# Products of zeros beside the edge passes, and a propagation loop with eight kept blocks, three turn banks and written-out steps

**Profiler page.** One profiled execution on the slowest core, in us unless ns is written; L12 is line 12 of the kernel. 1 busy time (PEld: TensorE's weight loads), 2 busy tenths in 40 slices (PEclk: granted clock), 3 DMA queues, 4 the chain that ended last, 5 costly groups with the idle time before them and its releaser, 6 DMA issues.

```text
span 4648.7 us, 81580 instructions
## 1 busy us (share of the span) xinstructions
PE 3242.7 (70%) x20011; PEld 2161.2 (46%) x20012; DVE 2832.8 (61%) x10579; ACT 935.9 (20%) x3266; POOL 3035.8 (65%) x3058
## 2 busy tenths in 40 slices
PE   1231007888887999999878876788868778656665
PEld 1230003444444333333366665666656666545554
DVE  7962009999997111111278886788877888755554
ACT  0000002334332000000022222222222222211221
POOL 2788776656557888850067774677756777557776
PEclk9999999999997999999889996899887999855555
DMA  4411113333337999999522223222232222311112
GB/s 145 107 34 16 9 32 92 82 81 87 81 83 177 357 361 345 361 351 365 218 65 63 61 63 42 65 61 63 62 43 64 63 62 62 43 26 28 28 28 30
DMA packets 293569, 511.60 MB, mean 110 GB/s; under 512 B 169174, under 2 KB 207203, under 8 KB 291962
## 3 DMA queue, kind: packets, MB, share of 16 engines
q1 hardware_dynamic: 118407, 353.77, 21.5%
q0 software_dynamic: 92160, 115.72, 14.3%
q10 hardware_dynamic: 82800, 40.01, 3.0%
HBM read 449.40 MB, written 58.97 MB: 109 GB/s over the span
## 4 chain that ended last, share of the span: by engine, by line
POOL 41%; PE 25%; issue 18%; DVE 9%; DMA 4%; DVEq 2%; ACT 1%; SPq 1%; POOLq 0%; ACTq 0%
POOL arena L761 31%; PE ps L1484 23%; POOL rows_dst L746 10%; DVE arena L1069 3%; DMA arena<-table,arena 1%; DVE arena L1071 1%; DMA arena<-rows_dst 1%; PE ps L1662 1%; DVEq L496 1%; DMA arena<-in_edge_attr_dram 1%; DVE arena L1087 1%; PE ps L1624 1%; DVEq L1069 0%; ACT arena L1420 0%; ACT arena L1367 0%
## 5 line engine op out<-in xcount | busy, mean ns | idle before, releaser
L761 POOL DMA_INDIRECT arena<-table,arena x2080 | 2037.1, 979 | 1274.2 <-issue 620.5
L1484 PE MATMUL ps<-arena 128*128 128x96 f32 (+3 forms) x9176 | 1481.2, 337 | 609.2 <-DVE arena L1105 249.8
L1484 PEld LDWEIGHTS ps<-arena 128*128 128x128 f32 (+3 forms) x9176 | 1023.3, 196 | 1035.8 <-issue 662.9
L1484 PE MATMUL ps<-arena,nodes 125*64 125x500 f32 (+3 forms) x3504 | 703.7, 543 | 41.7 <-DVEq L1178 16.3
L746 POOL DMA_INDIRECT rows_dst<-stage,arena x400 | 484.5, 1211 | 197.4 <-issue 121.6
L1087 DVE TENSOR_SCALAR arena<-iota_row_b,arena 128x128 f32<-128x128 bf16 x2080 | 582.1, 297 | 0.0
L719 POOL DMA_INDIRECT rows_src<-stage,stage_at x400 | 483.8, 1210 | 117.3 <-issue 110.8
L1099 DVE TENSOR_TENSOR arena<-ps,arena 128x256 f32<-128x256 f32 x416 | 176.5, 424 | 528.1 <-DMA arena<-table,arena 511.7
L1484 PEld LDWEIGHTS ps<-arena,nodes 125*64 125x64 f32 (+1 forms) x3504 | 266.6, 137 | 435.4 <-issue 411.2
L1086 DVE TENSOR_SCALAR arena<-iota_row_b,arena 128x128 bf16<-128x128 bf16 x1664 | 456.4, 276 | 2.6 <-DVE arena L1240 0.7
L1069 DVE TENSOR_SCALAR arena<-iota_row_b,arena 128x128 bf16<-128x128 bf16 x1716 | 445.2, 322 | 0.0
(11 more groups left out here) (281 smaller groups left out, 3580.3 us busy)
## 6 DMA issues: line engine op xcount, KB each, us to landing
arena<-dense SPq DMA_DIRECT2D x360, 750.0 KB, 7.5
dense<-arena ACTq DMA_DIRECT2D x150, 250.0 KB
arena<-table,arena POOLq DMA_INDIRECT x2080
arena<-rows_dst SPq DMA_DIRECT2D x208, 96.0 KB
arena<-pair_rows SPq DMA_DIRECT2D x12, 976.6 KB
arena<-dense SPq DMA_DIRECT2D x6, 1750.0 KB
rows_dst<-stage,arena POOLq DMA_INDIRECT x400
rows_src<-stage,stage_at POOLq DMA_INDIRECT x400
```

The costliest lines, as they stand in the source:

```text
L761: nc.gpsimd.indirect_dma_start(rows[:, u, k, 0:width], None, frm, bass.IndirectOffsetOnAxis(ap=p[:, c, j, c_other:c_other + 1].bitcast(I32 ...
L1484: return nc.tensor.matmul(to, lhsT, rhs, start=start, stop=stop, skip_group_check=True)
```

**Old kernel.**

- time, median of 3: 4650.81 us (4643.96 to 4651.84)
- profiled execution, its own time: 4650.57 us
- span of the profiled execution: 4648.7 us
- TensorE matmul busy: 3242.7 us, 70%
- VectorE busy: 2832.8 us, 61%
- GpSimd busy: 3035.8 us, 65%
- ScalarE busy: 935.9 us, 20%
- mean granted TensorE clock: 0.879
- chain that ended last: POOL 41%, PE 25%, issue 18%, DVE 9%

**Computes.**

```python
def step(h, _):                      # layer 1, K = 10 times
    agg = jax.ops.segment_sum(h[s] * wn[:, None], d, num_segments=n)
    return ((1.0 - ALPHA) * agg + ALPHA * feat_0, None)
...
for l in range(3):                   # layer 2
    hx = h @ W_node[l]
    ef = jax.nn.relu(edge_attr @ W_e1[l] + b_e1[l]) @ W_e2[l] + b_e2[l]
    xi, xj = hx[dst], hx[src]
    att_in = jnp.concatenate([xi, xj, edge_attr], axis=-1)
    a = jax.nn.sigmoid(jax.nn.relu(att_in @ Wa1[l] + ba1[l]) @ Wa2[l] + ba2[l])
    out = jax.ops.segment_sum(a * (xj + ef), dst, num_segments=n) + bias[l]
    ...                              # layer norm, ReLU, residual
...
e = jnp.concatenate((x_i, x_j - x_i), axis=1)      # layer 3
h = jnp.einsum('ec,oc->eo', e, W)
...                                  # batch norm, h * sigmoid(h)
x_out = jax.ops.segment_sum(h, row, num_segments=x_bk_c.shape[0])
```

**Patch.** Three things. In an attention unit TensorE carries out ten, in a unit of the last pass eighteen additional bf16 products of a 128x128 block of zeros with 128x512 zeros, which are added to the bank of the last node blocks; half of them stand before the sum of the messages and half behind it. Propagation keeps eight blocks of a group instead of seven and streams 17 in slots of 3, 3, 3, 3, 2 and 3 blocks; the last slot lies in memory that VectorE's t1 used. The turned sums alternate between three banks, each turn's transposes are written behind products of the following group, a step begins before the last two groups of h are ready, and the ten steps are written out for TensorE where a hardware loop stood.

```diff
@@ -65,10 +65,14 @@
 EV = 2
 EO = 4
 DB0 = 6
-NR = 7
-GB = 3
-NG = (HI - NR) // GB
-assert NR + NG * GB == HI
+NR = 8
+GROUPS = (3, 3, 3, 3, 2, 3)
+NG = len(GROUPS)
+GROUP_AT = [NR + sum(GROUPS[:g]) for g in range(NG)]
+assert NR + sum(GROUPS) == HI and GROUPS[-1] * CW <= HI * D
+LATE_G = min(g for g in range(NG) if GROUP_AT[g] + GROUPS[g] > (CG - 2) * CB)
+TURN_BANK = (6, 7, 5)
+assert NR <= (CG - 2) * CB
 GR, GC, GP = 4, EJ // 4, 32
 CHUNKS = [4] + [8] * 12
 CHUNK_AT = [sum(CHUNKS[:c]) for c in range(len(CHUNKS))]
@@ -314,7 +318,9 @@
         kept = carve([128, CG - 1, NR, CW])
         kept_last = carve([128, HI, LO])
         slots_from = used[0]
-        slots = carve([128, NG, GB, CW])
+        slots = [carve([128, n, CW]) for n in GROUPS[:-1]]
+        slots.append(nodes[:, 3, 0:GROUPS[-1] * CW].rearrange("p (b w) -> p b w", w=CW))
+        kept_sums = carve([LO, CB, D])
         oT = carve([128, 2, CW])
         oT_last = carve([128, LO])
 
@@ -450,6 +456,7 @@
         ev_out = [sem(f"ev_out{g}") for g in range(EO)]
         kept_in = sem("kept_in")
         layer1_start = sem("layer1_start")
+        last_slot_free = sem("last_slot_free")
         slot_in = [sem(f"slot_in{g}") for g in range(NG)]
         slot_used = sem("slot_used")
         group_done = sem("group_done")
@@ -648,7 +655,9 @@
                 with sp.Fori(0, CG - 1) as c:
                     for g in range(NG):
                         sp.wait_ge(slot_used, (s * (CG - 1) + c) * NG + (g + 1))
-                        sp.dma_start(slots[:, g], dense[bass.ds(c, 1), :, NR + g * GB:NR + (g + 1) * GB, :].rearrange(
+                        if g == NG - 1:
+                            sp.wait_ge(last_slot_free, 1)
+                        sp.dma_start(slots[g], dense[bass.ds(c, 1), :, GROUP_AT[g]:GROUP_AT[g] + GROUPS[g], :].rearrange(
                             "o p b w -> (o p) b w")).then_inc(slot_in[g], 16)
             for l in range(LAYERS):
                 sp.wait_ge(acc_done, l + EP_L2)
@@ -1178,27 +1187,29 @@
             v.sem_inc(h_ready, CG)
             nc.vector.tensor_scalar(fs[:], hs[:], ALPHA, None, ALU.mult)
             link(nc.vector.scalar_tensor_tensor(xs[:], t1[:], ALPHA, xs[:], ALU.mult, ALU.add))
+            v.sem_inc(last_slot_free, 1)
             start = done[0]
 
-            def next_h(n, first, count, h, h_next):
+            def next_h(n, bank, first, count, h, h_next):
 
                 bl = bass.ds(first, count)
-                sums = ps[0:LO, 7, 0:count * 2 * D].rearrange("p (k c) -> p k c", k=count)
+                sums = ps[0:LO, bank, 0:count * 2 * D].rearrange("p (k c) -> p k c", k=count)
                 v.wait_ge(turned, n + 3)
                 nc.vector.tensor_tensor(t2[:, bl, :], h[:, bl, :], sums[:, :, 0:D], ALU.add).then_inc(dve_step, 1)
                 v.wait_ge(dve_step, n * 2 + (start + 1))
                 nc.vector.tensor_tensor(t2[:, bl, :], t2[:, bl, :], sums[:, :, D:2 * D], ALU.add).then_inc(turned_read, 1)
                 v.wait_ge(turned_read, n + 2)
-                nc.vector.tensor_tensor(t1[:, bl, :], t2[:, bl, :], keep[:, bl].unsqueeze(2).to_broadcast([LO, count, D]),
+                nc.vector.tensor_tensor(kept_sums[:, 0:count, :], t2[:, bl, :], keep[:, bl].unsqueeze(2).to_broadcast([LO, count, D]),
                                         ALU.mult).then_inc(dve_step, 1)
                 v.wait_ge(dve_step, n * 2 + (start + 2))
-                nc.vector.tensor_tensor(h_next[:, bl, :], t1[:, bl, :], fs[:, bl, :], ALU.add).then_inc(h_ready, 1)
+                nc.vector.tensor_tensor(h_next[:, bl, :], kept_sums[:, 0:count, :], fs[:, bl, :], ALU.add).then_inc(h_ready, 1)
 
             with v.Fori(0, STEPS // 2) as s2:
                 for half, (h, h_next) in enumerate(((hs, hs2), (hs2, hs))):
-                    with v.Fori(0, CG - 1) as c:
-                        next_h((s2 * 2 + half) * CG + c, c * CB, CB, h, h_next)
-                    next_h((s2 * 2 + half) * CG + (CG - 1), (CG - 1) * CB, 1, h, h_next)
+                    with v.Fori(0, (CG - 1) // 2) as i:
+                        for p in range(2):
+                            next_h((s2 * 2 + half) * CG + i * 2 + p, TURN_BANK[p], (i * 2 + p) * CB, CB, h, h_next)
+                    next_h((s2 * 2 + half) * CG + (CG - 1), TURN_BANK[2], (CG - 1) * CB, 1, h, h_next)
             done[0] += 2 * STEPS * CG
             v.wait_ge(h_ready, CG * (STEPS + 1))
 
@@ -1572,6 +1583,11 @@
                     ins = mm(ps[:, b, :], zeros_b[:, 0:128], zeros_b[:], stop=False)
                 return ins
 
+            def add_zeros(count):
+
+                for _ in range(count):
+                    mm(ps[:, FB, :], zeros_b[:, 0:128], zeros_b[:], start=False, stop=False)
+
             def finish_pass():
                 mm(ps[:, FB, :], zeros_b[:, 0:128], zeros_b[:], start=False).then_inc(acc_done, 1)
 
@@ -1654,43 +1670,41 @@
 
                 return mm(ps[half * D:(half + 1) * D, bank, 0:width], h[:, b, :], bin_, start=first, stop=last)
 
-            def turn(n, frm, count):
+            def turn(n, bank, frm, count):
 
                 pe.wait_ge(oT_ready, n + 1)
-                pe.wait_ge(turned_read, n + 1)
+                pe.wait_ge(turned_read, n)
                 for k in range(count):
-                    ins = nc.tensor.transpose(ps[0:LO, 7, k * 128:(k + 1) * 128], frm[:, k * LO:(k + 1) * LO], ident[:])
+                    ins = nc.tensor.transpose(ps[0:LO, bank, k * 128:(k + 1) * 128], frm[:, k * LO:(k + 1) * LO], ident[:])
                 ins.then_inc(turned, 1)
 
-            with pe.Fori(0, STEPS // 2) as s2:
-                for half, h in enumerate((hs, hs2)):
-                    s = s2 * 2 + half
-                    with pe.Fori(0, (CG - 1) // 2) as i:
-                        for p in range(2):
-                            c = i * 2 + p
-                            flat_kept = kept.rearrange("p c b w -> p (c b w)")
-
-                            def kept_bin(b):
-                                return flat_kept[0:LO, bass.ds(c * (NR * CW) + b * CW, CW)]
-                            if p == 0:
-                                pe.wait_ge(h_ready, (s + 1) * CG)
-                            for g in range(NG):
-                                pe.wait_ge(slot_in[g], (s * (CG - 1) + c + 1) * 16)
-                                for j in range(GB):
-                                    b = NR + g * GB + j
-
-                                    if b < 2 * NR:
-                                        times(p, h, b - NR, kept_bin(b - NR), CW, 0, b == NR, False)
-                                    ins = times(p, h, b, slots[0:LO, g, j, :], CW, 1 if b < 2 * NR else b % 2,
-                                                b == NR, b >= HI - 2)
-                                ins.then_inc(slot_used, 1)
-                                if p == 1 and g == 1:
-                                    turn(s * CG + c - 1, oT[:, 0, :], CB)
-                        turn(s * CG + i * 2 + 1, oT[:, 1, :], CB)
-                    for b in range(HI):
-                        ins = times(2, h, b, kept_last[0:LO, b, :], LO, b % 2, b < 2, b >= HI - 2)
-                    ins.then_inc(group_done, 1)
-                    turn(s * CG + (CG - 1), oT_last, 1)
+            for s in range(STEPS):
+                h = (hs, hs2)[s % 2]
+                for c in range(CG - 1):
+                    if c == 0:
+                        pe.wait_ge(h_ready, (s + 1) * CG - 2)
+                    for g in range(NG):
+                        if c == 0 and g == LATE_G:
+                            pe.wait_ge(h_ready, (s + 1) * CG)
+                        pe.wait_ge(slot_in[g], (s * (CG - 1) + c + 1) * 16)
+                        for j in range(GROUPS[g]):
+                            b = GROUP_AT[g] + j
+
+                            if b < 2 * NR:
+                                times(c % 2, h, b - NR, kept[0:LO, c, b - NR, :], CW, 0, b == NR, False)
+                            ins = times(c % 2, h, b, slots[g][0:LO, j, :], CW, 1 if b < 2 * NR else b % 2,
+                                        b == NR, b >= HI - 2)
+                        ins.then_inc(slot_used, 1)
+                        if g == 0 and c == 0 and s:
+                            turn(s * CG - 1, TURN_BANK[2], oT_last, 1)
+                        if g == 1 and c:
+                            turn(s * CG + c - 1, TURN_BANK[(c - 1) % 2], oT[:, (c - 1) % 2, :], CB)
+                for b in range(HI):
+                    if b == HI // 2:
+                        turn(s * CG + (CG - 2), TURN_BANK[1], oT[:, 1, :], CB)
+                    ins = times(2, h, b, kept_last[0:LO, b, :], LO, b % 2, b < 2, b >= HI - 2)
+                ins.then_inc(group_done, 1)
+            turn(STEPS * CG - 1, TURN_BANK[2], oT_last, 1)
             pe.wait_ge(turned_read, CG * STEPS + 1)
 
             def project(ph, w, width):
@@ -1758,8 +1772,10 @@
                     ins.then_inc(lin_ready, 1)
```

(4 more changed lines are left out.)

**Outcome.** About level: a run takes 0.4% less time than it did.

The changed kernel takes 4630.64 us (median of 8 runs) against 4649.62 us for the kernel before, a ratio of 0.996 with a 95% interval of 0.9949 to 0.9971: about 19 us or 0.4% faster. The prediction was 4965 us.

What follows compares the result with a forecast made beforehand. Propagation was taken as bound by TensorE, the four gathering passes by GpSimd until the zeros put TensorE ahead. 4650 - 40 (propagation) + 280 (attention) + 75 (last pass) gave about 4965 us, range 4870 to 5060.

Steps and rivals of the forecast that it cites:

- the forecast's 355 us: Cost of the zeros in attention and the last pass: plus 280 us and plus 75 us.
- the cost in attention: Three attention layers: ten added products make TensorE's unit 5.9 us against GpSimd's 5.01, plus 280 us.
- the cost in the last pass: Last pass: eighteen added products make a unit 5.7 us with waits, 0.7 us more over 104 units, plus 75 us.
- propagation's gain: Propagation: hidden TensorE waits shorten a step from 78.1 to about 74.1 us, ten times, minus 40 us.
- which is 3.7 us of work at full clock: Attention unit: TensorE's busy 4.01 us at mean clock 0.92 was taken as 3.7 us of work.
- the denser work would bring the full clock: Last pass: the added products raise the clock from 0.50 to full; otherwise a unit takes 11 us, some 550 more.
- each product costs its 0.21 us in full: Attention: one more product of 500 bf16 columns costs 0.21 us on TensorE, ten 2.1 us.
- GpSimd's 5.01 us rule the four passes: Four gathering passes: GpSimd's gathers, 1.25 us each, set 5.01 us per unit of four, whatever TensorE does.
- TensorE would take the lead from it: Attention: with ten added products TensorE needs 5.9 us a unit with waits and overtakes GpSimd.
- The rival of the prediction: Zeros only fill TensorE's waiting time, GpSimd keeps the pace, propagation's gain alone remains: 4610 us; chance of faster 0.04.
- fewer streamed blocks keep the transfers in step: Propagation: streaming 17 instead of 18 blocks lets transfers follow the shorter step of about 74.1 us.

**Why the prediction was wrong.**

**The main cause of the measured outcome.** Propagation became 49 us shorter (820.6 to 771.4), and the eighteen added products of a last-pass unit took 26 to 29 us of it back, the ten of an attention unit 5 to 8 (by the traces and by the medians). Without any added product the kernel took 4590.26 us, 49.8 us under the kernel before on the same chip; with sixteen instead of eighteen in the last pass it took 4595.21 us. So the zeros do nothing but cost, as forecast, but their cost is about a tenth of the forecast's 355 us. Of the 334 us between 4965 and 4630.64, the cost in attention was set some 273 too high, the cost in the last pass some 48, and propagation's gain 9 too low.

**The step that failed: "which is 3.7 us of work at full clock".** The prediction took the busy time of TensorE in an attention unit, 4.01 us, scaled it by the clock of 0.92, and added ten products of 0.21 us: 5.8 us, with waits 5.9. The work itself is 2.9 us. It showed as soon as TensorE had no gaps: the unit takes 5.05 us, and 5.92 with fourteen products, which both leave 2.9. Busy time with gaps between short pieces counts more than work: a unit of the kernel before that ran at full clock was busy for 3.9 us. About half of that 1.0 us is the ends of pieces ahead of a gap, 0.16 to 0.17 us each, which the next piece overlaps when it stands ready; the other half is pieces that take longer when TensorE comes to them idle, and why they do isn't shown. In the forecast 0.8 us of it was left (3.7 less 2.9), and it put waits of 0.1 on top. At 5.05 us the unit exceeds GpSimd's 5.01 by 0.04 and not by 0.9: of 280 us in three layers 5 to 8 were left.

The Trainium skill, "TensorE: Matmul & The Clock Gate", section "Step-by-step: what each phase is for", says that the drain of one matmul overlaps the fill of the next, so that a lone one costs more than one in a stream. The trace agrees: in the unit with ten added products one transpose is listed with 0.27 us, and the next piece starts 0.11 us behind its start. "Perfetto Trace Analysis" of the Trainium skill, section "Tensor Engine Instruction (MATMUL, LD_WEIGHTS)", adds that the end of such a record is estimated from the instruction's size and not observed; no run here shows how it is worked out.

**The last pass** went by the same step, with a smaller error: 3.39 us at clock 0.50 was taken as 1.7 us at full clock, and waits of 0.2 were put on top. The unit's own work is 1.47 us, no waits came on top, the unit is 5.31 us and not 5.7, and the cost 26 to 29 us and not 75. That the denser work would bring the full clock was right (0.50 to 0.99), and so was that each product costs its 0.21 us in full.

**Who sets the pace.** That GpSimd's 5.01 us rule the four passes and that TensorE would take the lead from it was right: GpSimd's share of the chain fell from 41% to 19%, TensorE's rose from 25% to 57%. With sixteen products in a unit of the last pass, 4.9 us of work, that pass cost 1 us more than without any. The rival of the prediction, zeros that only fill idle time and a time of 4610 us, missed as well, by 21 us, but lay nearer; with sixteen products in the last pass the kernel came close to it, 44.9 us under the kernel before where the rival said 40.

**The clock.** Full clock brought no time: in the last pass sixteen products a unit hold the clock at 0.99 and no products leave it at 0.50, and the two kernels spend 553.3 and 552.3 us there and on the output. The Trainium skill advises under "Why this matters for your kernels" of "TensorE: Matmul & The Clock Gate" to keep TensorE busy so that the clock stays full. The clock did become full here, 0.99 in the last pass with sixteen as with eighteen products; the time did not follow, since with sixteen and with none GpSimd's gathers set some 5.0 us a unit.

**Propagation** was forecast at minus 40 us and came to minus 49. The waits were summed from the rows as 4.0 us a step, and a step became 4.8 us shorter: the rows show only part of the time that TensorE loses at a wait. That fewer streamed blocks keep the transfers in step was right and matters: with seven kept blocks the kernel without zeros took 4611.05 us, 20.8 more than with eight. The other 28 to 30 us are not divided among the three banks, the later transposes, the early start and the written-out steps by any run.

**What to carry to other kernels.**

Busy time of short matmul pieces with gaps between them can be well over their work, here 3.9 us for 2.9; before adding work to TensorE, take a stretch where it is never idle, or count from start to start, and treat the result as a threshold against the engine that sets the pace. Raising the granted clock pays only where TensorE sets the pace: read that from the wait that ends last in the stage. When a wait is removed from a loop that streams at a transfer share of 0.96, remove bytes with it.

**What the runs showed of the hardware.**

The streamed transfers shared their engines with GpSimd's small row scatters: the same 18 blocks came at 364 to 371 GB/s with a share of 1.01 in the steps beside the scatters, and at 377 GB/s with a share of 0.97 behind them.

The mean clock within an attention pass went from 0.93 to 1.00 by filling about one microsecond of gaps in each unit of 5 us; in the last pass, products of zeros took the clock from 0.50 to 0.99. Products of zeros count for the granted clock.
